# Narrower rounds in a top-32 search, a negated head maximum, and a layer norm's statistics on ScalarE instead of VectorE

### Which function is being tuned?

```python
def _L0_gnn_ref(A, X, W, b):                 # X: layer-normed x, (8, 2048, 256)
    ...
    scores = jnp.where(mask, pri, neg_inf)    # pri = -column number
    vals, idx = jax.lax.top_k(scores, S)      # S = 25: the first 25 neighbours
    feats = jax.vmap(lambda x, i: x[i])(X, idx)
    agg = feats.max(axis=2)
    ...
    out = relu(concat([X, agg]) @ W + b)
def _L0_ffn_ref(x, ...):
    ...
    sw = softmax((xm @ W_slice.T + b_slice) / temp)   # 8 heads of 64 slices per node
    st = einsum('bhnc,bhng->bhgc', fx, sw) / ...       # 64 slice tokens per graph
    ot = _hydra(st, ...)                               # small mixer over the 64 tokens
    out = einsum('bhgc,bhng->bhnc', ot, sw)
    return out @ out_w.T + out_b
x = x + _L0_gnn_ref(adj, _layernorm(x), ...)
x = x + _L0_ffn_ref(_layernorm(x), ...)
```

### Which lines change?

Three parts. The second search has its candidates in order of segments, and round r looks at and replaces in the first 8(r+1) segments of them only (64, 128, 192 and 208 columns in place of 208 each time). The head maxima are written negated by the reduction itself, so that the multiplication by -1 goes. The mean and the variance of the first layer norm are made by ScalarE: one pass with a sum, a small operation that makes -mean, one pass that squares the difference and sums it, then the root as before; VectorE's two statistics operations and their semaphore go. The first batch's table, made ahead of the loop, and the second layer norm are as they were.

```diff
                 for r in range(TOP // 8):
                     v.drain()
-                    for best, values in jobs:
-                        v.max(best[:, 8 * r:8 * r + 8], values)
+                    for best, values, reach in jobs:
+                        v.max(best[:, 8 * r:8 * r + 8], values[:, 0:reach[r]])
                     if r < TOP // 8 - 1:
                         v.drain()
-                        for best, values in jobs:
-                            v.match_replace(values, best[:, 8 * r:8 * r + 8], values, 0.0)
-
-            by_segment = (top_keys, keys[:, :])
-            by_column = (first, cand[:, :, :].rearrange("p s e -> p (s e)"))
+                        for best, values, reach in jobs:
+                            part = values[:, 0:reach[r]]
+                            v.match_replace(part, best[:, 8 * r:8 * r + 8], part, 0.0)
+
+            by_segment = (top_keys, keys[:, :], [NSEG] * (TOP // 8))
+            by_column = (first, cand[:, :, :].rearrange("p s e -> p (s e)"),
+                         [min(8 * (r + 1), CAND) * SEG for r in range(TOP // 8)])
...
             def head_maxima(m):
                 v.wait_ge(logits_psum, m + 1)
-                v.tensor_reduce(head_max[:, :], bank[5][:, :].rearrange("p (h g) -> p h g", h=H), AX_X, ALU.max)
-                v.drain()
-                v.tensor_scalar(head_neg[:, :], head_max[:, :], -1.0, None, ALU.mult).then_inc(max_ready, 1)
+                v.tensor_reduce(head_neg[:, :], bank[5][:, :].rearrange("p (h g) -> p h g", h=H), AX_X, ALU.max,
+                                negate=True).then_inc(max_ready, 1)
...
                     if exists(n - 1):
                         head_maxima(n - 1)
-                    for slot, q in to_normalise(p, s, prepare):
-                        ln1_stats(slot, q + 1)
-
                     if exists(n + 4):
                         make_keys(n + 4)
...
             def normalise1(m, s, q):
                 act.wait_ge(table_stored[s], 16 * (q + 1))
-                act.wait_ge(ln1_var_ready, m + 1)
-                normalise(ln_out[:, s, :], ln_x[:, s, :], mv1[:, s, :], rstd1, normed_ready)
+                act.wait_ge(lnx_landed[s], 16 * (q + 1))
+                nc.scalar.activation(ln_out[:, s, :], ln_x[:, s, :], ACT.Copy, accum_out=moments1[:, 0:1])
+                act.drain()
+                nc.scalar.activation(moments1[:, 1:2], moments1[:, 0:1], ACT.Copy, scale=-1.0 / C)
+                act.drain()
+                nc.scalar.activation(ln_out[:, s, :], ln_x[:, s, :], ACT.Square, bias=moments1[:, 1:2],
+                                     accum_out=moments1[:, 2:3])
+                act.drain()
+                nc.scalar.activation(rstd1[:, 0:1], moments1[:, 2:3], ACT.Ln, scale=1.0 / C, bias=eps_col[:, 0:1])
+                act.drain()
+                nc.scalar.activation(rstd1[:, 1:2], rstd1[:, 0:1], ACT.Exp, scale=-0.5)
+                act.drain()
+                nc.scalar.activation(rstd1[:, 3:4], moments1[:, 1:2], ACT.Identity, scale=rstd1[:, 1:2])
+                act.drain()
+                nc.scalar.activation(ln_out[:, s, :], ln_x[:, s, :], ACT.Identity, scale=rstd1[:, 1:2],
+                                     bias=rstd1[:, 3:4]).then_inc(normed_ready, 1)
```

More of the change, by code:

```diff
@@ L133, in adj_ffn @@
         xn2_t = sb("xn2_t", [P, 2, P])
-        head_max = sb("head_max", [P, H])
         head_neg = sb("head_neg", [P, H])
@@ L146, in adj_ffn @@
         ln_out = sb("ln_out", [P, 2, C])
-        stats1 = sb("stats1", [P, 2, 6])
-        mv1 = sb("mv1", [P, 2, 2])
+        moments1 = sb("moments1", [P, 4])
         rstd1 = sb("rstd1", [P, 4])
@@ L231, in adj_ffn @@
         agg_ready = sem("agg_ready")
-        ln1_var_ready = sem("ln1_var_ready")
         normed_ready = sem("normed_ready")
@@ L591, in _ @@
         def _(v):
-            def ln1_stats(s, loads):
-                v.wait_ge(lnx_landed[s], 16 * loads)
-                v.bn_stats(stats1[:, s, :], ln_x[:, s, :])
-                v.drain()
-                v.bn_aggr(mv1[:, s, :], stats1[:, s, :]).then_inc(ln1_var_ready, 1)
             def make_keys(m):
@@ L668, in _ @@
                 v.sem_inc(out_stored[s], 16)
-            v.sem_inc(ln1_var_ready, TILES)
             v.sem_inc(normed_ready, TILES)
```

### What did one profiled run look like?

The page is one execution under the profiler, slowest core; times in us unless marked ns, Lnnn a source line. Parts: engine busy times, 40 slices in busy tenths (PEclk is TensorE's granted clock), DMA queues, the critical chain, the costliest instruction groups (busy, mean ns, idle before and its releaser), DMA issues.

```text
span 4224.0 us, 39680 instructions
## 1 busy us (share of the span) xinstructions
PE 2497.1 (59%) x7792; PEld 1390.7 (33%) x7792; DVE 3102.8 (73%) x5765; ACT 1708.9 (40%) x4940; POOL 3067.0 (73%) x3252
## 2 busy tenths in 40 slices
PE   2444445655567556665566555666556665667568
PEld 1222222332334323342333322333333432334336
DVE  6766768867778767787777877778768877678643
ACT  3443434443344443453444443444434444334220
POOL 6777777777777777777777777777777777777740
PEclk9666667677676777676677777767767776667767
DMA  7555555555555565565555565556555565555533
GB/s 240 170 167 172 164 172 163 162 181 188 174 176 187 188 196 177 174 192 186 176 187 179 181 201 173 177 173 197 186 188 177 174 200 176 177 162 184 166 110 102
DMA packets 342740, 747.27 MB, mean 177 GB/s; under 512 B 73195, under 2 KB 189551, under 8 KB 326128
## 3 DMA queue, kind: packets, MB, share of 16 engines
q0 software_dynamic: 153600, 419.64, 33.2%
q1 hardware_dynamic: 170480, 291.64, 20.2%
q10 hardware_dynamic: 18432, 33.56, 2.1%
HBM read 660.67 MB, written 83.89 MB: 176 GB/s over the span
## 4 chain that ended last, share of the span: by engine, by line
POOL 37%; issue 15%; PE 13%; DVE 13%; ACT 8%; DVEq 8%; DMA 4%; ACTq 1%; POOLq 0%; SPq 0%
POOL sb_gathered L582 37%; DVE sb_agg L760 7%; DVEq L762 6%; DMA sb_gathered<-normed_table,sb_indices 4%; ACT sb_expo L986 2%; ACT sb_mask L977 2%; PE bank L1138 1%; PE bank L1210 1%; PE bank L1149 1%; ACT sb_mask L980 1%; PE bank L1283 1%; PE bank L1267 1%; PE bank L1230 1%; DMA sb_sw_cur<-turned_weights 1%; ACTq L979 1%
## 5 line engine op out<-in xcount | busy, mean ns | idle before, releaser
L582 POOL DMA_INDIRECT sb_gathered<-normed_table,sb_indices x3200 | 3055.2, 955 | 1002.3 <-issue 984.0
L760 DVE TENSOR_REDUCE sb_agg<-sb_gathered 128x256 f32<-128x6400 f32 x128 | 1402.1, 10954 | 7.3 <-DMA sb_gathered<-normed_table,sb_indices 7.3
L1210 PE MATMUL bank<-sb_gnn_w,sb_h_t 128*128 128x256 f32 x1024 | 466.3, 634 | 723.9 <-ACT sb_h_t L1026 723.9
L986 ACT ACTIVATE sb_expo<-bank,sb_head_neg 128x64 f32<-128x64 f32 x1024 | 305.4, 323 | 1447.6 <-DVE sb_head_neg L737 1447.6
L1210 PEld LDWEIGHTS bank<-sb_gnn_w,sb_h_t 128*128 128x128 f32 x1024 | 314.9, 322 | 833.3 <-ACT sb_h_t L1026 766.6
L977 ACT ACTIVATE sb_mask<-sb_adj_t 128x2048 bf16<-128x2048 int32 x128 | 504.7, 3943 | 35.8 <-DMA sb_adj_t<-in_adj 35.8
L1205 PE MATMUL bank<-sb_ident,sb_agg_f 128*128 128x128 f32 x256 | 74.0, 384 | 493.2 <-DVE sb_agg_f L763 493.2
L997 ACT ACTIVATE sb_swt_out<-bank 128x128 f32<-128x128 f32 x512 | 134.9, 278 | 528.4 <-PE bank L1156 528.4
L1159 PE MATMUL bank<-sb_sw,sb_xn 128*128 128x512 f32 x512 | 345.6, 813 | 0.0
L1149 PE MATMUL bank<-sb_mask,sb_pack 128*128 128x256 bf16 x1024 | 191.6, 350 | 220.2 <-ACT sb_mask L980 195.9
L1230 PE MATMUL bank<-sb_wlog,sb_xn_t 128*128 128x512 f32 x512 | 270.2, 653 | 60.6 <-ACT sb_xn_t L1037 60.6
(11 more groups left out here) (198 smaller groups left out, 3631.1 us busy)
## 6 DMA issues: line engine op xcount, KB each, us to landing
sb_adj_t<-in_adj SPq DMA_DIRECT2D x128, 1024.0 KB
sb_gathered<-normed_table,sb_indices POOLq DMA_INDIRECT x3200
turned_weights<-sb_swt_out ACTq DMA_DIRECT2D x128, 256.0 KB, 6.2
sb_sw_cur<-turned_weights SPq DMA_DIRECT2D x112, 256.0 KB, 6.7
sb_x_t<-in_x SPq DMA_DIRECT2D x128, 128.0 KB
sb_xn_t<-normed_table SPq DMA_DIRECT2D x128, 128.0 KB, 6.3
x_rows<-sb_x SPq DMA_DIRECT2D x128, 128.0 KB
sb_ln_x<-in_x SPq DMA_DIRECT2D x112, 128.0 KB
```

What stands on the lines that cost most here:

```text
L582: pool.indirect_dma_start(out=gathered[:, s, k * C:(k + 1) * C], out_offset=None, in_=tables[own], in_offset=bass.IndirectOffsetOnAxis(ap= ...
L760: v.tensor_reduce(agg[:, :], gathered[:, s, :].rearrange("p (k c) -> p c k", k=S), AX_X, ALU.max).then_inc(gather_free, 1)
L986: last = nc.scalar.activation(expo[:, cols], bank[5][:, cols], ACT.Exp, bias=head_neg[:, h:h + 1], accum_out=head_sum[:, h:h + 1])
L1210: mm(bank[4][:, 0:C], h_t[:, k, :], wg[:, k, :], start=(k == 0), stop=False)
```

### How long did it take before?

| | |
|---|---|
| time, median of 3 | 4223.28 us (4219.12 to 4224.62) |
| profiled execution | 4225.85 us, its span 4224.0 us |
| busy: GpSimd, VectorE, TensorE, ScalarE | 3067.0, 3102.8, 2497.1, 1708.9 us |
| VectorE, neighbour maximum (L760) | x128, mean 10954 ns |
| VectorE, searches: maximum of 256 / 208 columns (L612) | x512, mean 428 / 360 ns |
| VectorE, searches: replacement in 256 / 208 columns (L616) | x384, mean 409 / 359 ns |
| VectorE, statistics of the first layer norm (L594, L596) | x112, mean 419 and 182 ns |
| VectorE, sum of waits for gathered rows (before L640) | 376.0 us in 59 waits |
| VectorE, sum of waits for the first projection (before L793) | 136.3 us in 103 waits |

### Faster or slower?

The edit cost 0.54% of the run time.

The changed kernel takes 4245.7 us in the median of four runs (4238.19 to 4248.71), the one before 4221.2 us in the median of four (4217.69 to 4224.62): 24.5 us or 0.54% more, ratio 1.0054 with a 95% interval of 1.0041 to 1.0066. The profiled execution is the shortest of the four (4238.19 us, span 4236.4 us), so that its trace shows only about half of the loss: 12.4 us of span over that of the kernel before (4224.0 us).

What follows compares the result with a forecast made beforehand. GpSimd's gathers were taken to set the time; 4 to 5 us net loss in each of six batches made about +26 us, with under 2 us back at start and end: 4247 us, 0.6% slower, range 4214 to 4280 us.

Steps and rivals of the forecast that it cites:

- GpSimd sets the time, and little can be won: In the loop: 3,200 gathers run almost without a gap; at most about 18 us (18.3 us in 33 waits) can be won.
- VectorE's saving is not a saving of time: In an ordinary tile: VectorE's saving, 1.4 us together, only lengthens its wait for the gathered rows.
- The part of the narrower rounds: VectorE's second search, per tile: 240 fewer columns in the maxima and 240 in the replacements save some 0.5 us.
- ScalarE's added stretch: Ahead of h copy and mask: new passes add about 1.7 us, less 0.28 us for the negation, 1.4 us.
- About five tiles a batch: Mixing tiles, from the second batch on: in about five a batch ScalarE stands on the chain, each longer by 1.4 us.
- Which consumer: On ScalarE: the added work, about 1.7 us, stands ahead of the h copy and the mask, named together.
- Seven us of loss a batch, 2.5 back, in six batches: Mixing batches: 7 us lost, some 2.5 us back where VectorE leads; 4 to 5 us for each of six, about +26 us.
- The way to the other side: Most mixing tiles: ScalarE has room ahead of the mask, most of 18.3 us waits go, 4208 us; faster by over 0.2%: 0.16.

### Why was the prediction right, and where its terms were off?

**The cause.** The change costs 24.5 us (4221.2 to 4245.7 us) because ScalarE makes the layer norm's statistics ahead of the mask, in the ten tiles of a batch in which the mixer of the batch before runs in between. With the same instructions but the layer norm behind the mask the kernel took 4216.2 us; with it between the h copy and the mask, 4251.0 us. With ScalarE's statistics kept only in the tiles outside the mixing stretch it took 4216.4 us. What the later mask costs shows at one place a batch: at tile 8 of batches 2 to 6 (counted from 0) the gathers start late, 22.2 us in five waits in the profiled execution, where it was 9.4 us in four waits before.

**GpSimd sets the time, and little can be won.** Right. In the changed kernel the gathers run from 31.9 to 4079.3 us, 31.3 us a tile, and VectorE can only add waits to them. With the statistics back on VectorE, so with only the narrower rounds and the negation, the kernel took 4214.6 us against 4220.4, 5.8 us less. The size was misread, though: the prediction took 18.3 us in 33 waits as what could be won, and 29 of the 33 are the ordinary 0.3 us between two gathers, so 9.4 us were there to take. With the statistics on ScalarE only outside the mixing stretch no wait was longer than 0.3 us, and the kernel still took 4216.4 us; with the layer norm behind the mask its median was 4216.2 us.

**VectorE's saving is not a saving of time.** Right. Its busy time fell by 147 us, its wait for the first projection rose from 136.3 to 416.3 us. The part of the narrower rounds was right in size too: per tile the maxima and replacements of the second search went from 2.52 to 2.02 us, 0.5 us as forecast. The Trainium skill, in Perfetto Trace Analysis, section Identifying the Most-Contended Engine, says of the engine with the highest occupancy: "Optimize this engine first." VectorE and GpSimd stood at 73% each here. Relieving VectorE without loading ScalarE (the narrower rounds and the negation) won 5.8 us; with the statistics given to ScalarE, at 40%, the kernel lost 24.5 us, so here the measured times decide, and they go by the place of the work on ScalarE and not by the busy shares. The Trainium skill, in Perfetto Trace Analysis, section Optimization Strategy, says to find the gaps between slices on the engine to be optimised, within the regime, and the semaphores that it waits on there. With GpSimd as that engine the trace agrees: its gaps lie at tile 8 of batches 2 to 6, and the chain followed back from there leads to the mask on ScalarE.

**ScalarE's added stretch was said to be 1.7 us, and net of the negation 1.4.** The mechanism was right, the size a little off. From the end of the exponentials to the h copy it was 1.48 us in the median and became 2.91, so 1.43 us. The estimate had taken each new pass over 256 columns at the 0.60 us of the final one; they took 0.44 us (copy with a sum) and 0.51 us (square with a bias). The negation gives some of it back, 0.38 us and not 0.28: with the statistics back on VectorE the mask started 5.94 us after the neighbour maximum, before 6.32 (medians over tiles 0 to 3, 6, 8 and 9 of batches 2 to 6). In the whole change it came 1.06 us later, at 7.38 us.

**About five tiles a batch.** Right. The chain that ended last goes through ScalarE's mask in 4 to 6 tiles in each of batches 2 to 6 before, 23 in all, and in 4 to 7, 28 in all, in the changed kernel.

**Which consumer.** The prediction named the h copy and the mask together. It is the mask: the kernel with the layer norm between the two, so with the h copy early (3.84 us) and the mask late (7.57 us), took 4251.0 us, although VectorE's wait for the first projection, which the h copy feeds, was down to 89.0 us. On the chain the mask is followed by TensorE's packing, and that by the mixer's step that VectorE needs.

**Seven us of loss a batch, 2.5 back, in six batches.** The net came out right (26 us forecast, 24.5 measured), and this is in part luck, as two slips offset each other. ScalarE's statistics alone cost 30.7 us, not 42 (six times 7), and the two other parts gave back 5.8 us, not 15. And it is five batches, 2 to 6: in batch 1 the finishing of tiles of the batch before starts only after the mixing stretch, and there VectorE's lead at tile 8 (from the end of its maximum that frees the buffer to the start of the gathers) shrank from 10.9 to 4.8 us without reaching zero. Per batch that is 6.1 us of loss (30.7 / 5) and 4.9 net (24.5 / 5).

**The way to the other side** (ScalarE has room ahead of the mask, VectorE's saving counts, 4208 us) did not come about: that needs the layer norm behind the mask, where ScalarE waits for TensorE's transposes, and then the kernel is 3.9 us faster than before (4216.2 against 4220.0 us, ratio 0.9989 with an interval of 0.9979 to 0.9998).

### What carries over to other kernels?

Before work is moved from a busy engine to an idle one, ask what the idle engine does next and who waits for that: here 1.4 us a tile ahead of the mask cost 25 to 31 us, and the same 1.4 us behind it cost nothing that the runs can tell (4216.2 us, and 4214.6 with the statistics on VectorE). An engine that is 40% busy can have no room at one point and 4 us of it a few instructions later (behind the mask ScalarE waited 542.5 us in 127 waits for TensorE's transposes, 4.3 us each); the room is read from the waits between its instructions, not from its share. A row of waits wants its longest and its count beside its sum: 18.3 us in 33 waits were 9.4 us in four. And where one queue issues most DMAs in order, as SyncE does here, work whose result it stores must not be moved late, or the loads behind that store go late too: this cost some 375 us (4620.9 against 4245.7 us).

### What did the runs show of the hardware that was not expected?

- A layer norm moved from the middle to the end of the tile on ScalarE, with the same work, took 4620.9 us where the change took 4245.7: SyncE waited 3064.7 us for the rows of that store instead of 2051.8, and the loads behind it in its order started late.
- ScalarE's passes over 128 x 256 took 444 ns as a copy, 508 ns as a square with a bias per row and 600 ns with a scale and a bias per row; reading the accumulator added 229 and 186 ns as the trace shows them, partly overlapped.
- VectorE's maximum of 8 took 209, 276, 344, 359 and 428 ns for 64, 128, 192, 208 and 256 columns: 0.9 to 1.4 ns a column from one width to the next and, by an estimate drawn down from the two smallest, 142 ns besides (209 - 67), so that halving the width does not halve the time.
- The stalls add up in few places: five waits of 2.6 to 6.5 us, one in each of five batches, are all that GpSimd waits for VectorE in the changed kernel's profiled execution beyond waits of 0.3 us.
- The same 3200 gathers were busy for 3049.0 us in one profiled execution and for 3061.2 in another on another chip (statistics back on VectorE; layer norm behind the mask). That is 12 us that no wait accounts for, as much as lies between the profiled executions of the kernel before and the changed one; what sets it stays open.
